# Attention heads on two 64-row halves of the TensorE array, in the first stage of a Perceiver block

## What was changed

- The two heads of a pair no longer share one contraction. Head 0 stands on partitions 0 to 48, head 1 on 64 to 112 (high query and key, high query and low key, the row of the maximum, low query and high key: 49 rows). A matmul works on one of these halves of the array, and each half writes its own PSUM bank. `q_stack` has 256 instead of 512 columns a pair and no zeros that are multiplied.
- A score tile (512 columns) now holds one head with two blocks of 128 keys; it is made by two matmuls of 256 columns. A unit is both heads with 512 keys and 128 queries (two matmuls of 512 columns, one for each half), reduced to two maxima at once.
- The scores of a step and one unit are interleaved: score, unit half of the other head, score, for each head in turn; then the values of one step instead of two. There are three score banks in rotation, one bank for the values, and two pairs of banks for the units.
- The keys of pairs 0 and 1 are stacked by DMA from SBUF. The keys of heads 8 to 15 are projected in steps 1, 5, 9 and 13 of pair 1, 1024 columns at a time, and no longer ahead of pair 0.
- The row of the maximum is copied by ScalarE (two rows) instead of VectorE. Weights and context rows for later layers are loaded in smaller pieces, later.

```diff
 RP = 2 * DH
-RS = 3 * RP
-UNITS = NC * 2 * QT
+HP, ONE_ROW, RS = 64, 2 * DH, 3 * DH + 1
+UNITS = (S // PK) * QT
 PRING = 8
 UN4 = KT // 2
-UNITS_AHEAD, FIRST_UNITS, TURN_ROUND, LEAD = 2, (3, 3, 2, 2, 2, 2, 2, 2), 6, 2
-GATHER_ROUND, OUT_ROUND = 2, 5
-HEADS_BANK, SUMS_BANK = 6, (2, 0)
-EARLY_V, LATE_V, LATE_K = 4, 4, 2
-THIRD_FROM, THIRD_TO = 8, 26
...
+LEAD, TURN_STEP, MORE_UNITS = 5, STEPS - 3, (2, 6)
+KEY_STEPS = (1, 5, 9, 13)
+GATHER_STEP, OUT_STEP = 5, 11
+HEADS_BANK, SUMS_BANK = 1, 0
+SCORE_BANKS, PV_BANK = (4, 5, 6), 7
+EARLY_V, LATE_V = 2, 2
...
-        q_stack = place("q_stack", NP, 2 * L, dt=F32R)
+        q_stack = place("q_stack", NP, L, dt=F32R)
+        cursor[0] += NP * L * 4
...
+        SCORE_ORDER = [(0,)]
+        for pair in range(NP):
+            for step_of in range(STEPS):
+                if step_of == STEPS - 1 and pair + 1 < NP:
+                    SCORE_ORDER.append((pair + 1,))
+                SCORE_ORDER += [(pair, step_of, 0), (pair, step_of, 1)]
+
+        def score_bank(*entry):
+            return SCORE_BANKS[SCORE_ORDER.index(entry) % 3]
...
+        MAX_ORDER = [(0, un) for un in range(UNITS)] + [(1, un) for un in range(3)]
+        for pair in range(NP):
+            for step_of in range(STEPS):
+                MAX_ORDER += units_at(pair, step_of) + [(c,) for c in keys_at(pair, step_of)]
+
+        def max_bank(*entry):
+            return 2 * (MAX_ORDER.index(entry) % 2)
...
         def units_of(un):
-            return un // (2 * QT), (un // QT) % 2, un % QT
+            return un // QT, un % QT
...
-            def stack_first_k(c):
+            def stack_k(p, c):
+
                 sp.wait_ge(s("kl_done"), 2 * c + 2)
-                for blk, part in enumerate((k_hi, k_lo, k_hi)):
-                    sp.dma_start(f32(k_stack[blk * RP:(blk + 1) * RP, 0, c * CK:(c + 1) * CK]), f32(part[0:RP, c, :])
-                                 ).then_inc(s(f"ks_in0{c}"), 16)
+                for row, part in ((0, k_hi), (DH, k_lo), (ONE_ROW + 1, k_hi)):
+                    for j in range(2):
+                        r, dims = HP * j + row, RP * p + DH * j
+                        sp.dma_start(f32(k_stack[r:r + DH, p, c * CK:(c + 1) * CK]), f32(part[dims:dims + DH, c, :])
+                                     ).then_inc(s(f"ks_in{p}{c}"), 16)
 
             def load_k(p, c):
 
-                for blk, hl in enumerate((0, 1, 0)):
-                    sp.dma_start(f32(k_stack[blk * RP:(blk + 1) * RP, p % 2, c * CK:(c + 1) * CK]),
-                                 kd[hl, p * RP:(p + 1) * RP, c * CK:(c + 1) * CK]).then_inc(s(f"ks_in{p % 2}{c}"), 16)
+                cols = slice(c * CK, (c + 1) * CK)
+                for j in range(2):
+                    r, dims = HP * j, slice((2 * p + j) * DH, (2 * p + j + 1) * DH)
+                    sp.dma_start(f32(k_stack[r:r + 2 * DH, p % 2, cols]),
+                                 kd[dims].rearrange("d h s -> (d h) s")[:, cols]).then_inc(s(f"ks_in{p % 2}{c}"), 16)
+                    sp.dma_start(f32(k_stack[r + ONE_ROW + 1:r + RS, p % 2, cols]), kd[dims, 0, cols]
+                                 ).then_inc(s(f"ks_in{p % 2}{c}"), 16)
...
             def load_k(p, c):
 
-                for blk, hl in enumerate((0, 1, 0)):
-                    sp.dma_start(f32(k_stack[blk * RP:(blk + 1) * RP, p % 2, c * CK:(c + 1) * CK]),
-                                 kd[hl, p * RP:(p + 1) * RP, c * CK:(c + 1) * CK]).then_inc(s(f"ks_in{p % 2}{c}"), 16)
+                cols = slice(c * CK, (c + 1) * CK)
+                for j in range(2):
+                    r, dims = HP * j, slice((2 * p + j) * DH, (2 * p + j + 1) * DH)
+                    sp.dma_start(f32(k_stack[r:r + 2 * DH, p % 2, cols]),
+                                 kd[dims].rearrange("d h s -> (d h) s")[:, cols]).then_inc(s(f"ks_in{p % 2}{c}"), 16)
+                    sp.dma_start(f32(k_stack[r + ONE_ROW + 1:r + RS, p % 2, cols]), kd[dims, 0, cols]
+                                 ).then_inc(s(f"ks_in{p % 2}{c}"), 16)
...
+            def k_high_late(c):
+                bank = max_bank(c)
+                act.wait_ge(s(f"k_out{c}"), 16 * 2)
+                for parity in range(2):
+                    act.wait_ge(s(f"ks_in{parity}{c}"), stack_counts(parity))
+                act.wait_ge(s("k_ready"), NPC + c + 1)
+                act.activation(k_hi[:, c, :], ps[:, bank:bank + 2, :].rearrange("p a b -> p (a b)"), ACT.Copy
+                               ).then_inc(s("k_hi_ready"), 1)
+
+            def max_row(p):
+
+                bank = score_bank(p)
+                act.wait_ge(s("nmt_ready"), p + 1)
+                for j in range(2):
+                    r = HP * j + ONE_ROW
+                    act.activation(q_stack[r:r + 1, p, :], ps[0:1, bank, j * L:(j + 1) * L], ACT.Copy
+                                   ).then_inc(s("nm_row"), 1)
...
+            def project_late_k(c):
+                max_free(pe, c)
+                for half in range(2):
+                    ins = mm(ps[:, max_bank(c) + half, :], w_kv[:, P:2 * P],
+                             ct_raw[:, c * CK + half * PK:c * CK + (half + 1) * PK])
+                ins.then_inc(s("k_ready"), 1)
...
+            def max_half(p, un, j, last):
+
+                c, qt = units_of(un)
+                r = HP * j
+                if not last:
+                    if p == 0 and un == 0:
+                        pe.wait_ge(s("q0_in"), 16 * 6)
+                        pe.wait_ge(s("ones_row"), 2)
+                        pe.wait_ge(s("nm_zero"), 2)
+                    if p == 1 and un == 0:
+                        pe.wait_ge(s("q_in"), 16 * 8)
+                        pe.wait_ge(s("ones_row"), 4)
+                    if un % (2 * QT) == 0:
+                        pe.wait_ge(s(f"ks_in{p % 2}{c // 2}"), stack_counts(p))
+                    max_free(pe, p, un)
+                ins = mm(ps[:, max_bank(p, un) + j, :], q_stack[r:r + RS, p, qt * P:(qt + 1) * P],
+                         k_stack[r:r + RS, p % 2, c * PK:(c + 1) * PK])
+                if last:
+                    ins.then_inc(s("mx_ready"), 1)
+
             def max_unit(p, un):
-                c, j, qt = units_of(un)
-                if p == 0 and un == 0:
-                    pe.wait_ge(s("q0_in"), 16 * 6)
-                if p == 1 and un == 0:
-                    pe.wait_ge(s("q_in"), 16 * 6)
-                    pe.wait_ge(s("v_done"), VB)
-                if un % (2 * QT) == 0:
-                    pe.wait_ge(s(f"ks_in{p % 2}{c}"), 16 * 3 * (p // 2 + 1))
-                if UNITS * p + un >= 2:
-                    pe.wait_ge(s("mx_used"), UNITS * p + un - 1)
-                for hf in range(2):
-                    q0, k0 = j * L + qt * P, c * CK + hf * 512
-                    ins = mm(ps[:, 2 * (un % 2) + hf, :], q_stack[0:RS, p, q0:q0 + P], k_stack[0:RS, p % 2, k0:k0 + 512])
-                ins.then_inc(s("mx_ready"), 1)
+                for j in (1, 0):
+                    max_half(p, un, j, last=j == 0)
 
             def max_turn(p):
 
 
                 pe.wait_ge(s("nm_ready"), p + 1)
-                if p == 0:
-                    pe.wait_ge(s("v_done"), VB - LATE_V)
-                if p >= 1:
-
-                    pe.wait_ge(s("p_ready"), last_score(6 + p % 2, KT * p))
+                score_free(pe, p)
                 for c in range(2 * QT):
-                    ins = mm(ps[0:1, 6 + p % 2, c * P:(c + 1) * P], nm_t[:, c:c + 1], ident_r)
+                    ins = mm(ps[0:1, score_bank(p), c * P:(c + 1) * P], nm_t[:, c:c + 1], ident_r)
                 ins.then_inc(s("nmt_ready"), 1)
 
-            def scores(p, kt):
-                r = KT * p + kt
-                if kt == 0:
-                    pe.wait_ge(s("nm_row"), p + 1)
-                if kt == THIRD_FROM and 1 <= p < NP - 1:
+            def score_half(p, st, j, bk):
+                r, kt = HP * j, 2 * st + bk
+                return mm(ps[:, score_bank(p, st, j), bk * L:(bk + 1) * L],
+                          k_stack[r:r + RS, p % 2, kt * P:(kt + 1) * P], q_stack[r:r + RS, p, :])
+
+            def scores(p, st, unit=None):
+
+                if st == 0:
+                    pe.wait_ge(s("nm_row"), 2 * (p + 1))
+                if unit is None:
+                    for j in range(2):
+                        score_free(pe, p, st, j)
+                    for j in range(2):
+                        score_half(p, st, j, 0)
+                    for j in range(2):
+                        score_half(p, st, j, 1).then_inc(s("s_ready"), 1)
+                else:
+                    for j in range(2):
+                        score_free(pe, p, st, j)
+                        score_half(p, st, j, 0)
+                        max_half(*unit, 1 - j, last=j == 1)
+                        score_half(p, st, j, 1).then_inc(s("s_ready"), 1)
+
+            def values(p, st):
+                if st == 0 and p >= 1:
 
                     pe.wait_ge(s("o_evac"), p)
-
```

(170 more changed lines are left out.)

187 lines of the change are left out of this document (112 added, 75 removed).

## The program it belongs to

```python
Q = (x @ Wq.T).reshape(B, xN, NUM_HEADS, HEAD_DIM)
KV = (z @ Wkv.T).reshape(B, zN, 2, NUM_HEADS, HEAD_DIM)
K = KV[:, :, 0]
V = KV[:, :, 1]
attn = jnp.einsum('bqhd,bkhd->bhqk', Q, K) * SCALE
attn = jax.nn.softmax(attn, axis=-1)
O = jnp.einsum('bhqk,bkhd->bqhd', attn, V).reshape(B, xN, DIM)
return O @ Wo.T
```

## The kernel as it stood

| | |
|---|---|
| time, median of 3 runs | 436.53 us (435.66 to 437.86) |
| the profiled execution's own time | 432.27 us |
| its span, slowest core (core 2) | 430.5 us (cores 426.5 to 430.5) |
| TensorE (PE) busy | 404.3 us, 94% |
| VectorE (DVE) busy | 292.2 us, 68% |
| ScalarE (ACT) busy | 207.4 us, 48% |
| GpSimd (POOL) busy | 71.2 us, 17% |
| share of the chain that ended last | PE 80%, DVE 8%, issue 7%, ACT 2%, DMA 2% |

### One profiled run, no edit

The page is one execution under the profiler, slowest core; times in us unless marked ns, Lnnn a source line. Parts: engine busy times, 40 slices in busy tenths (PEclk is TensorE's granted clock), DMA queues, the critical chain, the costliest instruction groups (busy, mean ns, idle before and its releaser), DMA issues.

```text
span 430.5 us, 6957 instructions; the slowest of 8 cores (426.5 to 430.5 us)
## 1 busy us (share of the span) xinstructions
PE 404.3 (94%) x2660; PEld 261.2 (61%) x2660; DVE 292.2 (68%) x413; ACT 207.4 (48%) x397; POOL 71.2 (17%) x96
## 2 busy tenths in 40 slices
PE   1699999999999999999999998998998999999996
PEld 0456655555555555555554466654887997976453
DVE  2559978878787887877783235898678884932331
ACT  0443475676777767677778964121120433510400
POOL 2960003920000000000000000675100002500000
PEclk9999999999999999999999999699999999999999
DMA  7469996221885635212100039910370000073000
GB/s 188 118 164 339 215 324 193 75 73 38 236 254 131 176 104 166 63 48 75 39 0 2 2 104 322 355 52 0 105 287 0 2 0 2 1 241 152 0 2 6
DMA packets 15824, 50.07 MB, mean 116 GB/s; under 512 B 2720, under 2 KB 7088, under 8 KB 14640
## 3 DMA queue, kind: packets, MB, share of 16 engines
q1 hardware_dynamic: 15248, 49.11, 38.2%
q10 hardware_dynamic: 544, 0.52, 0.6%
HBM read 38.97 MB, written 8.98 MB: 111 GB/s over the span
## 4 chain that ended last, share of the span: by engine, by line
PE 80%; DVE 8%; issue 7%; ACT 2%; DMA 2%; POOL 1%; POOLq 0%; DVEq 0%; ACTq 0%
PE ps L694 78%; DVE h_st L1329 2%; DMA X<-in_x 2%; DVE ps L1323 2%; DVE xn L1227 1%; PE ps L1164 1%; DVE mxp L1243 1%; POOL rstd L443 1%; PE ps L710 1%; ACT probs L585 1%; DVE stats L1218 1%; DVE k_lo L1237 0%; ACT k_hi L549 0%; ACT xnT L539 0%; POOL qm_lo L525 0%
## 5 line engine op out<-in xcount | busy, mean ns | idle before, releaser
L1243 DVE TENSOR_REDUCE mxp<-ps 128x1 f32<-128x1024 f32 x128 | 151.2, 1220 | 38.4 <-PE ps L694 37.3
L585 ACT ACTIVATE probs<-ps 128x512 f32<-128x512 f32 x256 | 138.2, 596 | 54.7 <-PE ps L694 53.9
L694 PE MATMUL ps<-q_stack,k_stack 97*128 97x512 f32 x256 | 87.5, 426 | 0.7 <-ACT probs L585 0.5
L694 PE MATMUL ps<-k_stack,q_stack 96*128 96x512 f32 x256 | 76.5, 409 | 1.2 <-DVE mxp L1243 0.9
L694 PE MATMUL ps<-probs,v_all 128*17 128x256 f32 x1024 | 67.7, 382 | 0.0
L694 PEld LDWEIGHTS ps<-q_stack,k_stack 97*128 97x128 f32 x256 | 43.5, 188 | 35.7 <-ACT probs L585 24.4
L694 PEld LDWEIGHTS ps<-k_stack,q_stack 96*128 96x128 f32 x256 | 46.9, 189 | 18.9 <-issue 4.8
L694 PEld LDWEIGHTS ps<-probs,v_all 128*17 128x17 f32 x1024 | 23.5, 96 | 33.6 <-ACT probs L585 10.4
L443 POOL TENSOR_TENSOR rstd<-mv,minus_half 128x2 f32<-128x2 f32 x6 | 4.4, 727 | 234.7 <-DVE mv L1221 234.7
L694 PE MATMUL ps<-ct_raw,w_kv 128*128 128x512 f32 x32 | 17.6, 660 | 9.9 <-DMA w_kv<-in_wkvT 8.6
L513 POOL TENSOR_TENSOR hc<-h_st,c_bc 128x256 f32<-128x256 f32 x31 | 21.9, 723 | 18.2 <-DVE h_st L1329 13.7
(11 more groups left out here) (261 smaller groups left out, 532.1 us busy)
## 6 DMA issues: line engine op xcount, KB each, us to landing
w<-in_w SPq DMA_DIRECT2D x8, 2048.0 KB, 15.6
k_stack<-k_parts SPq DMA_DIRECT2D x84, 128.0 KB, 3.1
k_parts<-k_hi SPq DMA_DIRECT2D x8, 512.0 KB, 8.2
k_parts<-k_lo SPq DMA_DIRECT2D x8, 512.0 KB, 10.3
ct_raw<-in_ctxT SPq DMA_DIRECT2D x8, 256.0 KB, 8.7
w_all<-in_packed SPq DMA_DIRECT2D x1, 2012.0 KB, 11.2
k_stack<-k_hi SPq DMA_DIRECT2D x8, 128.0 KB, 2.4
rows<-in_rows SPq DMA_DIRECT2D x1, 1024.0 KB, 11.9
```

What stands on the lines that cost most here:

```text
L585: act.activation(probs[:, r % PRING, :], ps[:, score_bank(p, 2 * st + bk), :], ACT.Exp, scale=SCALE).then_inc(s("p_ready"), 1)
L694: return pe.matmul(out, lhsT, rhs, start=start, stop=stop, skip_group_check=True)
L1243: dve.tensor_reduce(mxp[:, p % 2, QT * j + qt, c:c + 1], ps[:, 2 * (un % 2):2 * (un % 2) + 2, :].rearrange("p a b -> p (a b)"), AX.X, ALU. ...
```

## Measured

Faster: a run takes 3.2% less time than it did.

| | before | after |
|---|---|---|
| median time | 437.01 us (4 runs) | 423.72 us (4 runs) |
| ratio of the comparison | | 0.9678 (95%: 0.9613 to 0.9744) |
| the profiled execution's own time | 432.27 us | 421.08 us |
| span of its slowest core | 430.5 us (core 2) | 419.4 us (core 6) |
| mean granted TensorE clock by core | 0.987 to 1.000 | 0.955 to 0.983 |

By the ratio the change saves about 14 us, half of the 27 us of the forecast's sum; the time lies within the forecast range, near its upper end.

The account below looks back on a forecast made before the run. TensorE was taken to bound the heads, with VectorE the next floor. Savings of 26 (seven pairs), 1 (last pair) and 4.5 us (start), less 5 us for late keys, sum to 27 us: 410 us, range 398 to 426 us.

Parts of the forecast that it names:

- TensorE bound the heads, and VectorE would be the next floor: Heads stage: TensorE sets 1.52 us a step; after the change VectorE's 1.18 us is the floor, 1.29 us taken.
- the forecast's 0.23 us a step: Seven pairs of 16 steps: each step falls from 1.52 to 1.29 us, saving 26 us.
- Scores and units side by side, 1.21 us a step falling to 0.6 or 0.7: Steps of the heads: score and unit products run on two array halves; with values TensorE needs 1.15 to 1.25 us.
- The late keys priced at 5 us: Pair 1: late keys give back about 5 us, as four more VectorE passes of 1024 columns, priced like a unit.
- Ahead of pair 0, 4 to 5 us saved: Before pair 0: TensorE's 17.2 us chain loses eight projections and half the unit time; VectorE's 16 units then bound it.
- The last pair, 1 us saved: Last pair of the heads, which has no units: the change saves 1 us there.
- The other side: Heads: halves do not run side by side, a step takes 1.6 us, time about 445 us; slower was given 0.08.

## Review

### Why the prediction was right in direction and half wrong in size

The forecast was 410 us (398 to 426), from a sum of 27 us. Measured were 423.7 us, 3.2% below before, and a span 11.1 us shorter. The main cause of the measured outcome: in the steady pairs the step fell from 1.52 to 1.22 us, because scores and units run on two halves of the array side by side until VectorE is full; that, with a shorter start, is worth about 30 us of the span, and keys projected inside pair 1 took 19 us of it back. With these late projections taken out the kernel took 400.0 us against 432.2 us before. That 423.7 us still lies in the range is partly luck: the start and the steady pairs gained some 3 us more than forecast, against the larger misses below.

**TensorE bound the heads, and VectorE would be the next floor: right.** The forecast gave a step 1.29 us; it took 1.22 us, with VectorE busy 59.6 of 60 us in the steady part. The page *TensorEngine Tiling (Array Packing)* of the Trainium skill, section *PSUM Bottleneck*, says that tiling speeds up TensorE but not the emptying of PSUM, and that the copy out of PSUM may become the limit after a large speedup. This trace agrees, with VectorE's 1.22 us a unit. Pairs 2 to 6 saved 20.5 us (123.4 to 102.9 us), where the forecast's 0.23 us a step gives 18.4 us, although pair 2 was slowed by the clock.

**Scores and units side by side, 1.21 us a step falling to 0.6 or 0.7: right in where it ends.** The 1.21 us were too high. The busy times of the groups behind them overlap and add up, with the values, to 114.6 us in a stretch of 100 us. A round of two steps before the change starts its scores and units at 135.52 us, its values at 137.63 us and the next round at 138.61 us, which is 1.06 us a step and 0.49 us for the values:

```profile
135.52 0.72 PE L694 MATMUL ps<-q_stack,k_stack 97*128 97x512 f32 x2
137.63 1.06 PE L694 MATMUL ps<-probs,v_all 128*17 128x256 f32 x16
138.61 0.73 PE L694 MATMUL ps<-q_stack,k_stack 97*128 97x512 f32 x2
```

In a step of the changed kernel the first score matmul and the unit half of the other head start at the same time, and the values follow 0.66 us later (timeline, the changed kernel):

```profile
129.77 0.38 PE L758 MATMUL ps<-q_stack,k_stack 49*128 49x256 f32 x1
129.77 0.49 PE L758 MATMUL ps<-k_stack,q_stack 49*128 49x512 f32 x1
130.43 0.63 PE L758 MATMUL ps<-probs,v_all 128*17 128x256 f32 x8
```

The same page of the Trainium skill, section *Key Properties*, says that different tiles can load weights and multiply in parallel; the two starts at 129.77 us agree. With only the order changed, so that neighbours share a half more often, the two halves still overlapped, the 0.66 us became 0.85 us and a steady pair rose from 20.1 to 21.65 us. With both heads' work on one half a steady pair rose to 47.2 us at half the clock. Halved, as an estimate of the least it could be at full clock, that is 23.6 us: at least 3.5 of the 4.5 us that a steady pair gained come from the two halves. In the first steps of that run, at full clock, scores and unit took 1.13 us a step, with the matmuls one after the other; the 0.66 us are thus due to the halves, and not to the order in single steps.

**The late keys priced at 5 us: this is the step that failed.** The forecast counted four more VectorE passes of 1024 columns. Taken out again, the keys were worth 18.8 us of the time, and pair 1 fell from 39.3 us to the 20.0 us of any steady pair. The pieces, by pairs 1 and 2 together (61.8 us on the slowest core; 40.1 us without late keys, on core 0):

| piece | us | from |
|---|---|---|
| TensorE's products, 4 x 1.9 us | 7.6 | pairs 1 and 2 were 47.7 us with the products alone |
| passing through ScalarE and VectorE | 7.6 | 55.3 us with extra matmuls that held the clock up |
| clock below full | 6.5 | 61.8 us as changed |

The sum held 5 us for VectorE's passes, which are a part of the second piece (four subtractions of about 1.23 us). The products, the waiting of the engines for each other and the clock were not in it. The extra matmuls take some time themselves, so the second piece is rather too large and the third too small; but core 0 of the changed kernel, at a clock of 0.98, took the same 35.2 us for pair 1 without them. The pieces add up to 21.7 us on the slowest core, whose clock was among the worst; the kernel's time fell by 18.8 us. A float32 product of 128 rows by 1024 columns takes TensorE 1.9 us, more than a whole step, and it is added to the pair in full even though VectorE and not TensorE is the steady limit. The likely reason, not tested, is that the buffers between the engines hold about one step of work. Then ScalarE's copy stands in its program ahead of the next exponentials and makes ScalarE wait for the product (2.65 us the first time), and TensorE waits for an exponential behind it.

**The clock was not considered.** The kernel before runs every pair at a granted clock of 1.00. The changed kernel has 0.86 in pair 1 and 0.87 in pair 2 of its slowest core, in two spells at 0.50, the lower level of 1.2 GHz: 6.8 us from 83.5 us, and 10.2 us from 110.8 us. Before them TensorE had stood still: 1.25 us until 81.90 us, and 2.1 us until 110.58 us, where the last late key and the row of the maximum meet at the end of pair 1. Two more stops of 1.25 us on this core had no spell behind them, so a stop alone does not bring one. Two runs bear on the cause. With five extra matmuls behind each late key product, which fill most of each stop, the clock was 0.98 and 1.00 and the two pairs were 6.5 us shorter. With TensorE's products alone, without ScalarE's and VectorE's part, it had no such stops in pairs 1 and 2, and all eight cores kept 1.00 there. The page *TensorE: Matmul & The Clock Gate* of the Trainium skill, section *What's actually happening*, says that the throttled state is the default and that activity releases it. The run with the extra matmuls agrees; the run with both heads on one half does not bear it out, since TensorE is shown busy for all of 189.0 us there and is granted 0.50. The clock also makes the time of the changed kernel scatter: pair 1 took 35.1 to 39.8 us over its cores, and before the change 24.9 us on all of them.

**Ahead of pair 0, 4 to 5 us saved: the direction was right, the size low.** The first exponential comes at 49.25 us instead of 56.50 us. Up to the end of pair 0 about 9.6 us are saved, where the forecast has 8.2 us with pair 0 included. The chain in the changed kernel passes through SyncE, which issues 48 small key stacks one after the other until 52 us, 0.59 us each, and TensorE stands 1.5 us for a key stack, until 67.79 us. This was read from the trace; no run tested what a shorter queue would give.

**The last pair, 1 us saved: wrong, it lost about 2 us.** It has no units, and the changed code waits for both score banks before the first of its four score matmuls. With each bank waited for by itself, 1.7 us of the stretch came back, and 0.6 us of pair 6. The layers behind the heads, which were not in the sum, lost 2.5 us in the profiled execution. All its cores had a clock of 0.81 for 15 to 16 us there, which no other profiled execution shows; why is open.

**The other side did not come.** It was that the halves do not run side by side and a step takes 1.6 us. Its price was near: with all of this work put on one half, the first steps, at full clock, give 1.69 us a step as an estimate (1.13 us for scores and unit, 0.56 us for the values). What the forecast had not seen is that the clock would go as well: the steady steps of that run took 2.95 us (47.2 us / 16).

### What to carry to other kernels

When a change makes TensorE's steady work shorter, ask what the next engine takes: here VectorE stopped the gain at 1.22 us a step. When work is moved into a pipeline with about one step of buffering, add up its passes on all engines that it visits, in program order, and not only its pass on the busiest one: here four key chunks cost 19 us, where one engine's passes were 5 us. Look at the granted clock of each stretch, too: here four stops of 1.25 to 2.1 us went with spells at half the clock that cost up to 6.5 us beyond the stops themselves.

### What was not expected of the hardware

- With all score and unit matmuls on partitions 0 to 48, TensorE is shown busy throughout pairs 3 to 6 and is still granted a clock of 0.50 for all of their 189.0 us. The same matmuls over both halves have 1.00 in the steady pairs, and so do those of 96 and 97 rows of the kernel before. Here the clock went with the part of the array that works and not only with how busy the engine is shown; the runs do not tell where the bound lies.
- Twenty matmuls whose result nobody uses, five behind each late key product, made pairs 1 and 2 of the slowest core 6.5 us shorter, as they stood where TensorE would have stood still.
- SyncE takes 0.59 us to issue one copy of 16 partitions by 1024 columns from SBUF to SBUF, and 0.42 us for a load from memory of the same columns, so the 48 copies of the first key stacks keep it busy until 52 us.
